# Six batch tiles of 32, 128, 128, 128, 64 and 32 rows in place of seven, with the biases in ScalarE's rectifying or as matmuls of bias rows

## The chip, the cores and the metric

One core of one Trainium2 chip runs the whole program. The metric is device microseconds of one execution. Its engines are TensorE (PE, with its weight loads as PEld), VectorE (DVE), ScalarE (ACT), GpSimd (POOL) and SyncE (SP), each with a queue of its own that is worked in order; they meet by semaphores alone.

## The reference

For 512 batch rows, 26 fields of 8 lookups are read from a table of 125,000 rows of 64 float32 and summed by field. That gives 1664 features a batch row. Three layers with a residual follow, and a sigmoid:

```
feat = emb_table[x].sum(axis=2).reshape(512, 1664)
for w1, b1, w2, b2 in layers:                 # hidden 1024, 1024, 512
    h = relu(feat @ w1 + b1)
    feat = relu(h @ w2 + b2 + feat)
return sigmoid(feat @ lin_w + lin_b)
```

All is float32. The weights w1 of the three layers are 6.8, 6.8 and 3.4 MB; the w2 are as large.

## The kernel before, in words

**Tiles.** `TILES` (L27) cuts the batch into 128, 128, 64, 64, 64, 32 and 32 rows. A tile of m rows has `side` = 128 / m. The activations are the stationary operand and the weights the moving one, so a tile of fewer rows would use only m columns of the array. `product.step` (L517) therefore issues `side` matmuls side by side, each with another share of the weight's columns and another group of m partitions of the sum.

**Gathers.** POOL (L323) issues one indirect DMA for each of the 832 columns of indices, each reading 128 table rows. A chunk of 128 features takes 16 of them in a tile of 128 rows, 8 in one of 64 and 4 in one of 32; there are 13 chunks (`FC`) a tile. They land in the ring `rows` of 80 columns (64 in the last tile); `chunk.after` (L157, L328) makes POOL wait until DVE has summed what the columns held. DVE sums a chunk in `add_rows` (L339). `REDUCED` (L32) says how many chunks of the next tile it sums between the layers of this one; the others come after this tile's last addition.

**Products.** A tile has six, here called p0 to p5: feat @ w1 (p0, p2, p4) and h @ w2 (p1, p3, p5). The w2 stay in SBUF. The w1 are read again for each tile, one slab of 128 rows at a time (512 KB in p0 and p2, 256 KB in p4), by SP (L298) into 6 slots; a slab's load waits on `slabs_used`, which PE raises when it is through with the slab that the slot held. In the last tile the slabs of p2 and p4 go to more homes (`home`, L177): the ring's areas and the rows of w2_0 that are no longer needed.

**From a product to the next.** A product's columns are cut into blocks, each with a PSUM bank `acc` (for p0 of a 64-row tile two of 256 columns, for p0 of a 32-row tile two of 128). ACT copies a finished bank to `by_batch` (L410), PE transposes it into `turned` (`turn`, L479), DVE adds the bias (hidden) or the residual (features) and writes `summed` (`add`, L353), ACT rectifies it into `hidden` or `feat` (L416). PE starts the next product with `HEAD` = 2 chunks of the first block alone, then transposes the last bank of the product before, then goes on. The bias b2 goes into `feat` ahead of the residual's addition: 13 ScalarE instructions (L442), in the last tile one of DVE (L377).

**Bags.** The summed lookups of a tile are transposed by `turn_bags` (L466) in units of 4, 4, 4 and 1 chunks, copied by ACT (L406) and multiplied in p0. A unit is turned one unit ahead.

**The end.** A tile ends with feat @ lin_w (L609), a sigmoid (L454) and the store of its part.

Of the kernel before, what the change touches and what calls it, by code (L numbers as in the profile page):

```python
# [7 lines left out]
ALU = mybir.AluOpType  # L8
# [3 lines left out]
P = 128  # L12
# [14 lines left out]
TILES = [128, 128, 64, 64, 64, 32, 32]  # L27
# [4 lines left out]
REDUCED = {(128, 128): [1, 1, 1, 1, 1, 1], (128, 64): [2, 2, 2, 2, 1, 1], (64, 64): [1, 1, 1, 1, 1, 0],  # L32
           (64, 32): [2, 3, 2, 2, 2, 0], (32, 32): [1, 2, 1, 1, 1, 0]}
REDUCED_AFTER = [REDUCED[pair] for pair in zip(TILES, TILES[1:])] + [[0] * 6]
EARLY = [0] + [sum(r) for r in REDUCED_AFTER[:-1]]

# [4 lines left out]
RING, LAST_RING = 80, 64  # L41
# [4 lines left out]
SLOTS = 6  # L46
SLABS = LAYERS * FC
# [11 lines left out]
class Tile:  # L59
# [3 lines left out]
    def __init__(self, t):  # L63
        self.t, self.m = t, TILES[t]
        self.side = P // self.m
        self.lookups = LOOKUPS // self.side
        self.columns = FPC * self.lookups
        self.last = t == LAST

    def h_blocks(self, n):  # L70
# [27 lines left out]
    def bag_order(self):  # L98
        return list(enumerate(u for u, count in enumerate(BAG_UNITS) for _ in range(count)))

    def slabs(self):
        return [(n, k) for n in range(LAYERS) for k, _ in (self.f_order() if n else self.bag_order())]

    def h_bankwise(self, n):
        return {1: 3, 2: 1, 4: 4 if n else 1}[self.side]

    def f_bankwise(self, n):
        return HC[n] // 2 if self.side == 4 else 4
# [5 lines left out]
def units_before(t, n=0, features=False):  # L114

    at = 0
    for tile in ALL[:t]:
        at += sum(len(tile.h_blocks(i)) + len(tile.f_blocks()) + 1 for i in range(LAYERS))
    tile = ALL[t]
    at += sum(len(tile.h_blocks(i)) + len(tile.f_blocks()) + 1 for i in range(n))  # L120
    return at + (len(tile.h_blocks(n)) if features else 0)


def banks_before(t, n=0, features=False):
    at = 0
    for tile in ALL[:t]:
        at += sum(len(tile.h_blocks(i)) + len(tile.f_blocks()) for i in range(LAYERS))
    tile = ALL[t]
    at += sum(len(tile.h_blocks(i)) + len(tile.f_blocks()) for i in range(n))
    return at + (len(tile.h_blocks(n)) if features else 0)  # L130


def bag_units_before(t):
    return t * len(BAG_UNITS)
# [11 lines left out]
def lay_out_chunks():  # L146
# [16 lines left out]
    return chunks  # L163


CHUNKS = lay_out_chunks()
# [10 lines left out]
def home(tile, i):  # L177

    if not tile.last or i < FC:
        return i % SLOTS  # L180
    ring = [at % SLOTS for at in range(FC - SLOTS, FC)]
    areas = [SLOTS + a for a in range(RING // AREA)]
    w2 = SLOTS + len(areas)
    inner = areas[LAST_RING // AREA:] + ring + areas[:LAST_RING // AREA] + [w2, w2 + 1]
    if i < 2 * FC:
        return inner[i - FC]
    return w2 + 2 + i - 2 * FC


def loads(t, i):  # L190

    slot = home(ALL[t], i)
    return (sum(home(ALL[b], at) == slot for b in range(t) for at in range(SLABS))
            + sum(home(ALL[t], at) == slot for at in range(i + 1)))


def used_before(t, i):

    slot = home(ALL[t], i)
    for b in range(t, -1, -1):  # L200
        for at in reversed(range(i if b == t else SLABS)):
            if home(ALL[b], at) == slot:
                return b * SLABS + at + 1
    return 0
# [7 lines left out]
PARAMS = LIN_W + FC  # L212

# [10 lines left out]
def recommender(nc, idx_d, table_d, consts_d, params_d, lin_b_d, w1_d, w2_d, out_d):  # L224
    with ExitStack() as ctx:
# [9 lines left out]
        feat = sb("feat", [P, FC, P])  # L235
# [10 lines left out]
        sums = {2: consts[:, HALVES:HALVES + P // 2], 4: consts[:, QUARTERS:QUARTERS + P // 4]}  # L246

# [15 lines left out]
        acc = [bank(f"acc{i}") for i in range(QUADS)]  # L263
        turned = [bank(f"turned{i}") for i in range(2)]
        lin_ps = bank("lin_ps")

# [4 lines left out]
        homes = sorted({home(tile, i) for tile in ALL for i in range(SLABS)})  # L271
        slab_in = {slot: sem(f"slab_in{slot}") for slot in homes}
# [10 lines left out]
        residual_ready = sem("residual_ready")  # L283
# [7 lines left out]
        def _(sp):  # L291
# [3 lines left out]
            sp.dma_start(params[:, :], params_d).then_inc(small_in, 16)  # L295
            sp.dma_start(lin_b[:, :], lin_b_d).then_inc(small_in, 16)

            def load(tile, i):  # L298
                n, k = tile.slabs()[i]
                slot = home(tile, i)  # L300
                before = used_before(tile.t, i)
                if before:

                    sp.wait_ge(slabs_used, before)
                if SLOTS <= slot < SLOTS + RING // AREA:

                    early = slot - SLOTS >= LAST_RING // AREA
                    sp.wait_ge(rows_added, LAST * FC if early else len(TILES) * FC)
                elif slot >= SLOTS + RING // AREA and not before:

                    sp.wait_ge(bank_done, banks_before(LAST, 1))
                sp.dma_start(slab_at(slot, HIDDENS[n]), w1_d[n][k * P:(k + 1) * P, :]).then_inc(slab_in[slot], 16)

            for tile in ALL:
                for i in range(SLABS):
                    load(tile, i)
# [6 lines left out]
        def _(pool):  # L323
            pool.wait_ge(first_idx_in, 16)
            for at, chunk in enumerate(CHUNKS):
                if chunk.index == LOADED_FIRST:
# [11 lines left out]
        def _(dve):  # L338
# [14 lines left out]
            def add(unit, u, out, turned_ap, other):  # L353

                dve.wait_ge(unit_turned, unit + 1)
                if u >= 2:

                    dve.wait_ge(unit_ready, unit - 1)
                nc.vector.tensor_tensor(out, turned_ap, other, ALU.add).then_inc(unit_added, 1)  # L359

            dve.wait_ge(small_in, 48)
            for tile in ALL:
                t, m = tile.t, tile.m
                for k in range(EARLY[t], FC):
                    add_rows(t, k)
                done = 0
                for n in range(LAYERS):
                    blocks = tile.h_blocks(n)
                    bias = params[:, B1[n]:B1[n] + HC[n]].unsqueeze(2).to_broadcast([P, HC[n], m])
                    first = units_before(t, n)  # L370
                    for s, b in enumerate(blocks):
                        add(first + s, first + s, by_side(summed[(first + s) % 2], tile, b),
                            by_side(turned[(first + s) % 2], tile, b), of_block(bias, tile, b))
                    if tile.last:

                        dve.wait_ge(bank_done, banks_before(t, n, True))
                        nc.vector.tensor_tensor(feat[:, :, 0:m], feat[:, :, 0:m],  # L377
                                                params[:, B2[n]:B2[n] + FC].unsqueeze(2).to_broadcast([P, FC, m]),
                                                ALU.add).then_inc(residual_ready, 1)
                    for _ in range(REDUCED_AFTER[t][2 * n]):  # L380
                        add_rows(t + 1, done)
                        done += 1

                    dve.wait_ge(residual_ready, t * LAYERS + n + 1)
                    blocks = tile.f_blocks()
                    first = units_before(t, n, True)
                    for s, b in enumerate(blocks):
                        add(first + s, first + s, by_side(summed[(first + s) % 2], tile, b),
                            by_side(turned[(first + s) % 2], tile, b), of_block(feat[:, 0:FC - 1, 0:m], tile, b))
                    u = first + len(blocks)  # L390
                    add(u, u, summed[u % 2][:, 0:m], turned[u % 2][:, 0:m], feat[:, FC - 1, 0:m])
                    for _ in range(REDUCED_AFTER[t][2 * n + 1]):
                        add_rows(t + 1, done)
                        done += 1

        @block.scalar
        def _(act):
# [3 lines left out]
            def copy_bags(tile, u):  # L401
                begin, count = sum(BAG_UNITS[:u]), BAG_UNITS[u]
                unit = bag_units_before(tile.t) + u

                act.wait_ge(bags_turned, unit + 1)
                nc.scalar.activation(feat[:, begin:begin + count, 0:tile.m],  # L406
                                     turned[unit % 2][:, 0:count * tile.m].rearrange("p (k b) -> p k b", k=count),
                                     ACT.Copy).then_inc(bags_copied, 1)

            def copy_bank(bank_index, s, b):  # L410

                act.wait_ge(bank_done, bank_index + 1)
# [252 lines left out]
```

## Time and profile before

| | |
|---|---|
| median of 3 runs | 1122.12 us (1120.85 to 1122.2) |
| the profiled execution's own time | 1120.2 us |
| its span | 1118.4 us |
| mean granted TensorE clock | 0.852 of full |
| PE, PEld busy | 590.7 us (53%), 327.9 us (29%) |
| DVE, ACT busy | 146.2 us (13%), 160.7 us (14%) |
| POOL busy | 785.4 us (70%), 832 gathers |
| HBM read | 164.16 MB, mean 147 GB/s |

The profile is of one execution. Times within it count from the span's start. What is idle on an engine off the path costs nothing, so the rows below are read for when work starts and what it waited for. A matmul of float32 shows as two instructions in the rows. The number before "us" in a row of the timeline is the start, then the duration of the merged stretch, the engine, the line, the operation, its operands and the count; in brackets stands the idle time before it and what ended it.

### The profile page before, as it was taken

The numbers are of one execution on the slowest core, as the hardware profiler recorded it, in microseconds if no ns is written. First come the engines' busy times: TensorE is split into PE (matmuls) and PEld (weight loads), VectorE is DVE, ScalarE is ACT, GpSimd is POOL, SyncE is SP. The second block draws the span as 40 slices with busy tenths as digits, with TensorE's granted clock in tenths as the row PEclk, the third lists the DMA queues.
The fourth block names the chain that finished last, engine by engine and source line by source line (L and its number), as shares of the span: only waits on it lengthen the run. The fifth ranks groups of instructions, "written<-read, shape, count | busy, mean of one in ns | idle before, by whom it ended". The sixth has DMA issues, their size and how long they took to land.

```text
span 1118.4 us, 11071 instructions
## 1 busy us (share of the span) xinstructions
PE 590.7 (53%) x4458; PEld 327.9 (29%) x4458; DVE 146.2 (13%) x209; ACT 160.7 (14%) x480; POOL 785.4 (70%) x836
## 2 busy tenths in 40 slices
PE   0000002025999603005999878832787149876788
PEld 0000001012546301002546544421334024443455
DVE  0101010010111201001112210120112101110111
ACT  0000000000321400000313311310223002221312
POOL 6777777777777777777777777777777777777100
PEclk9999997558999956557999989985899669997879
DMA  9921113115263413113362586542466336578684
GB/s 361 393 63 26 27 26 102 26 31 173 65 195 94 137 27 101 27 26 107 116 205 63 179 269 208 178 138 61 160 215 206 102 116 213 175 271 291 217 346 165
DMA packets 69187, 164.93 MB, mean 147 GB/s; under 512 B 18062, under 2 KB 18192, under 8 KB 69136
## 3 DMA queue, kind: packets, MB, share of 16 engines
q1 hardware_dynamic: 39892, 119.87, 30.0%
q0 software_dynamic: 26624, 27.32, 11.8%
q10 hardware_dynamic: 2620, 17.04, 3.9%
q8 instruction: 35, 0.57, 0.2%
q14 instruction: 16, 0.13, 0.0%
HBM read 164.16 MB, written 0.00 MB: 147 GB/s over the span
## 4 chain that ended last, share of the span: by engine, by line
POOL 53%; PE 19%; issue 19%; DMA 6%; ACT 2%; DVE 1%; SPq 0%; ACTq 0%
POOL rows L332 53%; PE acc L520 16%; DMA slot<-w 5%; PE turned L487 2%; ACT feat L442 1%; DMA rows<-table,idx_all 1%; DVE summed L359 1%; PE turned L476 1%; ACT hidden L419 0%; ACT by_batch L413 0%; DVE bags L348 0%; PE lin_ps L609 0%; ACT feat L419 0%; DMA idx_all<-idx 0%; PE turned L496 0%
## 5 line engine op out<-in xcount | busy, mean ns | idle before, releaser
L332 POOL DMA_INDIRECT rows<-table,idx_all x832 | 785.2, 944 | 255.6 <-issue 252.6
L520 PE MATMUL acc<-slot,feat 128*32 128x128 f32 (+4 forms) x2072 | 269.6, 378 | 36.1 <-DMA slot<-w 31.5
L520 PE MATMUL acc<-w_sb,hidden 128*64 128x416 f32 (+3 forms) x1440 | 244.3, 458 | 18.6 <-ACT hidden L419 18.4
L473 PE MATMUL turned<-consts,bags 128*128 128x128 f32 x26 | 7.2, 415 | 367.6 <-DVE bags L348 367.6
L520 PEld LDWEIGHTS acc<-slot,feat 128*64 128x64 f32 (+2 forms) x2072 | 148.5, 146 | 138.3 <-issue 70.7
L348 DVE TENSOR_REDUCE bags<-rows 128x128 f32<-128x512 f32 (+2 forms) x91 | 97.9, 1096 | 484.6 <-DMA rows<-table,idx_all 484.6
L520 PEld LDWEIGHTS acc<-w_sb,hidden 128*32 128x32 f32 (+2 forms) x1440 | 111.9, 142 | 120.2 <-issue 86.7
L473 PEld LDWEIGHTS turned<-consts,bags 128*128 128x128 f32 x26 | 4.4, 203 | 371.7 <-DVE bags L348 285.6
L406 ACT ACTIVATE feat<-turned 128x256 f32<-128x256 f32 (+4 forms) x28 | 10.3, 369 | 523.5 <-PE turned L473 379.9
L413 ACT ACTIVATE by_batch<-acc 128x416 f32<-128x416 f32 (+4 forms) x94 | 40.7, 433 | 217.5 <-PE acc L520 217.4
L476 PE MATMUL turned<-consts,bags 128*128 128x64 f32 (+1 forms) x130 | 21.5, 314 | 90.0 <-DVE bags L348 90.0
L359 DVE TENSOR_TENSOR summed<-turned,feat 128x384 f32<-128x384 f32 (+4 forms) x75 | 32.6, 435 | 250.5 <-issue 115.9
L442 ACT ACTIVATE feat<-feat,params 128x64 f32<-128x64 f32 (+2 forms) x234 | 60.7, 346 | 0.0
L487 PE MATMUL turned<-consts,by_batch 128*128 128x128 f32 x224 | 44.2, 292 | 10.6 <-ACT by_batch L413 10.2
L419 ACT ACTIVATE feat<-summed 128x384 f32<-128x384 f32 (+4 forms) x75 | 31.8, 425 | 119.6 <-DVE summed L359 118.4
L359 DVE TENSOR_TENSOR summed<-turned,params 128x256 f32<-128x256 f32 (+2 forms) x40 | 17.0, 425 | 234.6 <-PE turned L487 234.6
L476 PEld LDWEIGHTS turned<-consts,bags 128*128 128x128 f32 x130 | 18.9, 222 | 94.7 <-DVE bags L348 92.5
L487 PEld LDWEIGHTS turned<-consts,by_batch 128*128 128x128 f32 x224 | 26.6, 142 | 52.2 <-ACT by_batch L413 28.1
L419 ACT ACTIVATE hidden<-summed 128x256 f32<-128x256 f32 (+2 forms) x40 | 16.7, 416 | 67.0 <-DVE summed L359 67.0
L609 PE MATMUL lin_ps<-feat,params 128*1 128x64 f32 (+2 forms) x182 | 14.1, 227 | 1.5 <-ACT feat L419 1.2
L609 PEld LDWEIGHTS lin_ps<-feat,params 128*1 128x1 f32 x182 | 10.1, 84 | 4.7 <-ACT feat L419 2.3
L496 PE MATMUL turned<-consts,by_batch 128*32 128x64 f32 (+2 forms) x168 | 7.5, 236 | 0.0
(13 smaller groups left out, 24.9 us busy)
## 6 DMA issues: line engine op xcount, KB each, us to landing
slot<-w SPq DMA_DIRECT2D x175, 512.0 KB, 6.5
slot<-w SPq DMA_DIRECT2D x78, 256.0 KB, 4.1
w_sb<-w ACTq DMA_DIRECT2D x2, 6656.0 KB, 38.2
rows<-table,idx_all POOLq DMA_INDIRECT x832, 2.5
w_sb<-w ACTq DMA_DIRECT2D x1, 3328.0 KB, 58.1
w_sb<-w SPq DMA_DIRECT2D x13, 256.0 KB, 7.1
rows<-w SPq DMA_DIRECT2D x5, 512.0 KB, 7.6
w_sb<-w SPq DMA_DIRECT2D x2, 512.0 KB, 4.4
```

What stands on the lines that cost most here:

```text
L332: nc.gpsimd.indirect_dma_start(rows[:, (chunk.begin + g) * DIM:(chunk.begin + g + 1) * DIM], None, table_d, bass.IndirectOffsetOnAxis(ap=i ...
L348: nc.vector.tensor_reduce(bags[:, k, :].rearrange("p (f d) -> p f d", f=FPC), gathered.rearrange("p (f l d) -> p f d l", f=FPC, d=DIM), AX ...
L359: nc.vector.tensor_tensor(out, turned_ap, other, ALU.add).then_inc(unit_added, 1)
L406: nc.scalar.activation(feat[:, begin:begin + count, 0:tile.m], turned[unit % 2][:, 0:count * tile.m].rearrange("p (k b) -> p k b", k=count ...
L413: nc.scalar.activation(by_batch[:, b.first:b.first + b.width], acc[s][:, 0:b.width], ACT.Copy).then_inc(bank_copied, 1)
L419: nc.scalar.activation(out, source, ACT.Relu).then_inc(unit_ready, 1)
L442: last = nc.scalar.activation(feat[:, k, 0:m], feat[:, k, 0:m], ACT.Identity, bias=params[:, B2[n] + k:B2[n] + k + 1])
L473: last = nc.tensor.transpose(out, bag, ident)
L476: last = nc.tensor.matmul(out, bag, sums[tile.side], start=True, stop=True)
L487: last = nc.tensor.transpose(turned[u % 2][:, i * P:(i + 1) * P], by_batch[:, at:at + P], ident)
L520: last = nc.tensor.matmul(acc[s][j * m:(j + 1) * m, 0:blocks[s].width], source[:, order[at][0], 0:m], weights_at(at)[:, column:column + bl ...
L609: last = nc.tensor.matmul(lin_ps[0:1, 0:m], params[:, LIN_W + k:LIN_W + k + 1], feat[:, k, 0:m], start=at == 0, stop=at == FC - 1)
```

## The change

Tiles are now 32, 128, 128, 128, 64 and 32 rows, so six passes over the weights in place of seven; the gathers stay 832. The ring is 64 columns (32 in the last tile), the slots are 7, `summed` is gone. The biases of 128-row tiles go into ScalarE's rectifying, one instruction for each chunk of 128. In the smaller tiles (`small`) they are matmuls: the stationary operand is one column of the identity's first 24 rows, broadcast over the m rows, which picks one of 24 rows of `biases`. These matmuls open each bank. DVE adds only the residual, in place. p0 of a small tile has one bank of its own, one block, and bags turned one at a time. The code for doing a small tile's first product aside another tile's (`aside`) is there, but `ASIDE` is empty, so nothing is interleaved.

```diff
-TILES = [128, 128, 64, 64, 64, 32, 32]
+TILES = [32, 128, 128, 128, 64, 32]
+ASIDE = {}
+REDUCED = {(32, 128): [0, 1, 1, 0], (128, 128): [0, 2, 2, 1], (128, 64): [1, 4, 4, 1], (64, 32): [1, 5, 4, 1]}
-RING, LAST_RING = 80, 64
+RING, LAST_RING = 64, 32
-SLOTS = 6
+SLOTS = 7
...
+        self.small = self.side > 1
+        self.bag_units = [1] * FC if self.small else BAG_UNITS
     def h_blocks(self, n):
         share = HIDDENS[n] // self.side
+        if self.small and n == 0:
+            return [Block(0, share, 0, share // P)]
...
+    def head(self, p):
+        return HEAD if p and len(self.blocks_of(p - 1)) > 1 else 0
...
-        summed = [sb(f"summed{i}", [P, 512]) for i in range(2)]
+        biases = sb("biases", [BIAS_ROWS, QUAD])
+        first_acc = bank("first_acc")
...
+            def add_features(u, features, turned_ap):
+                dve.wait_ge(unit_turned, u + 1)
+                nc.vector.tensor_tensor(features, turned_ap, features, ALU.add).then_inc(unit_added, 1)
...
+            def rectify_hidden(tile, n, s):
+                b, u = tile.h_blocks(n)[s], units_before(tile.t, 2 * n) + s
+                act.wait_ge(unit_turned, u + 1)
+                if tile.small:
+                    last = nc.scalar.activation(of_block(hidden[:, 0:HC[n], 0:tile.m], tile, b),
+                                                by_side(turned[u % 2], tile, b), ACT.Relu)
+                else:
+                    for i in range(b.chunks):
+                        at = B1[n] + b.base + i
+                        last = nc.scalar.activation(hidden[:, b.base + i, :], turned[u % 2][:, i * P:(i + 1) * P],
+                                                    ACT.Relu, bias=params[:, at:at + 1])
+                last.then_inc(unit_ready, 1)
...
-                        for k in range(FC):
-                            last = nc.scalar.activation(feat[:, k, 0:m], feat[:, k, 0:m], ACT.Identity,
-                                                        bias=params[:, B2[n] + k:B2[n] + k + 1])
-                        last.then_inc(residual_ready, 1)
...
+            def add_bias(tile, p, s):
+                n, b, m = p // 2, tile.blocks_of(p)[s], tile.m
+                quad = QUAD if p % 2 else HIDDENS[n] // QUADS
+                for j in range(tile.side):
+                    at = j * QUADS // tile.side * quad + b.first
+                    for column in range(0, b.width, quad):
+                        row = (0 if p % 2 else LAYERS * QUADS) + n * QUADS + (at + column) // quad
+                        width, first = min(b.width, quad), (at + column) % quad
+                        last = nc.tensor.matmul(sum_of(tile, p, s)[j * m:(j + 1) * m, column:column + width],
+                                                ident[0:BIAS_ROWS, row:row + 1].to_broadcast([BIAS_ROWS, m]),
+                                                biases[:, first:first + width], start=column == 0, stop=False)
+                return last
...
+                if tile.small and head:
+                    begun = add_bias(tile, p, 0)
...
+                for i, (at, s) in enumerate(steps):
+                    if i == head:
+                        if p:
+                            turn(tile, p - 1, len(tile.blocks_of(p - 1)) - 1)
+                        if tile.small:
+                            for later in range(1 if head else 0, len(blocks)):
+                                begun = add_bias(tile, p, later)
...
+            def first_product(tile):
+                if not tile.aside:
+                    add_bias(tile, 0, 0)
+                for k in range(tile.aside, FC):
+                    if k in (tile.aside, FC - 1):
+                        turn_bags(tile, k)
+                    if k + 1 < FC - 1:
+                        turn_bags(tile, k + 1)
+                    last = first_step(tile, k, k == FC - 1)
```

## Rows read from the trace of the kernel before

**Rows 1.** What POOL waited for: engine, line, releaser, us in total, times, longest

```profile
POOL rows L332 <- issue: 252.6, 829, 0.3
POOL rows L332 <- DVE bags L348: 0.6, 2, 0.3
```

**Rows 2.** Timeline of POOL, the first gather and the last of 832

```profile
2.79 1.08 POOL L332 DMA_INDIRECT rows<-table,idx_all  x1 [2.33 <-DMA idx_all<-idx]
...
1040.23 0.94 POOL L332 DMA_INDIRECT rows<-table,idx_all  x1 [0.30 <-issue]
```

**Rows 3.** Chain that ended last, by time: the last 64-row tile's last gather and sum

```profile
910.41 6.11 DMA rows<-table,idx_all
916.54 1.03 DVE bags L348
```

**Rows 4.** Timeline of PE, second 128-row tile after its last bag, and into the next tile

```profile
525.34 0.48 PE L473 MATMUL turned<-consts,bags 128*128 128x128 f32 x1 [10.71 <-DVE bags L348]
...
626.03 3.06 PE L520 MATMUL acc<-w_sb,hidden 128*128 128x416 f32 x8 [0.97 <-ACT hidden L419]
630.22 0.55 PE L487 MATMUL turned<-consts,by_batch 128*128 128x128 f32 x3 [1.13 <-ACT by_batch L413]
...
642.64 2.00 PE L476 MATMUL turned<-consts,bags 128*128 128x64 f32 x16
644.57 3.67 PE L520 MATMUL acc<-slot,feat 128*64 128x256 f32 x32
```

**Rows 5.** Timeline of PE, the last 64-row tile, up to the next tile's first instruction

```profile
918.24 6.33 PE L520 MATMUL acc<-slot,feat 128*64 128x256 f32 x40
...
926.03 1.62 PE L520 MATMUL acc<-w_sb,hidden 128*64 128x416 f32 x8 [0.96 <-ACT hidden L419]
...
947.80 1.08 PE L520 MATMUL acc<-slot,feat 128*64 128x256 f32 x8 [1.18 <-DMA slot<-w]
...
980.39 1.62 PE L520 MATMUL acc<-w_sb,hidden 128*64 128x416 f32 x8 [0.72 <-ACT hidden L419]
...
986.50 0.55 PE L487 MATMUL turned<-consts,by_batch 128*128 128x128 f32 x3 [0.49 <-ACT by_batch L413]
...
991.83 1.97 PE L476 MATMUL turned<-consts,bags 128*128 128x32 f32 x16
```

**Rows 6.** Timeline of PE, the two 32-row tiles

```profile
1001.92 0.65 PE L520 MATMUL acc<-slot,feat 128*32 128x128 f32 x16 [1.66 <-DMA slot<-w]
...
1063.16 1.08 PE L476 MATMUL turned<-consts,bags 128*128 128x32 f32 x8
...
1070.04 0.65 PE L520 MATMUL acc<-slot,feat 128*32 128x128 f32 x16 [1.02 <-DMA slot<-w]
...
1079.55 0.47 PE L487 MATMUL turned<-consts,by_batch 128*128 128x128 f32 x1
1080.75 1.93 PE L520 MATMUL acc<-w_sb,hidden 128*32 128x256 f32 x16 [0.73 <-ACT hidden L419]
...
1116.28 0.22 PE L609 MATMUL lin_ps<-feat,params 128*1 128x32 f32 x2 [0.23 <-ACT feat L419]
```

**Rows 7.** Groups by line and shape: count, busy us, mean ns of one, idle before

```profile
L520 PE MATMUL acc<-w_sb,hidden 128*64 128x416 f32 x480 | 89.8, 518 | 10.1 <-ACT hidden L419 10.1
L442 ACT ACTIVATE feat<-feat,params 128x128 f32<-128x128 f32 x78 | 23.3, 386 | 0.0
L520 PE MATMUL acc<-w_sb,hidden 128*32 128x256 f32 x320 | 25.4, 435 | 2.9 <-ACT hidden L419 2.9
L359 DVE TENSOR_TENSOR summed<-turned,params 128x512 f32<-128x512 f32 x8 | 5.5, 691 | 62.2 <-PE turned L487 62.2
L419 ACT ACTIVATE hidden<-summed 128x512 f32<-128x512 f32 x8 | 5.0, 630 | 18.8 <-DVE summed L359 18.8
```

**Rows 8.** Stretches: length, busy us of PE, PEld, DVE, ACT, POOL; granted clock, DMA share, GB/s

```profile
1019.00:1037.00 18.00, 10.36 (x222) 6.75 (x222) 1.43 (x5) 1.69 (x6) 13.71 (x15) 0.74 0.76 263
...
1080.00:1090.00 10.00, 9.13 (x132) 4.87 (x131) 1.50 (x4) 1.44 (x5) 0.00 (x0) 0.71 1.02 404
```

More of the change, by code:

```diff
@@ L133, in bag_units_before @@
 def bag_units_before(t):
-    return t * len(BAG_UNITS)
+    return sum(len(tile.bag_units) for tile in ALL[:t])
 class Chunk:
@@ L295, in _ @@
             sp.dma_start(params[:, :], params_d).then_inc(small_in, 16)
+            sp.dma_start(biases[:, :], biases_d).then_inc(small_in, 16)
             sp.dma_start(lin_b[:, :], lin_b_d).then_inc(small_in, 16)
[L298 to L301, printed above, removed]
+            for i, (t, n, k) in enumerate(USES):
+                slot, before = HOMES[i], used_before(i)
                 if before:
@@ L362, in _ @@
             for tile in ALL:
-                t, m = tile.t, tile.m
-                for k in range(EARLY[t], FC):
+                t, m, feat = tile.t, tile.m, feat_of(tile)
+                for k in range(REDUCED_BEFORE[t], FC):
                     add_rows(t, k)
                 done = 0
[L367 to L380, printed above, removed]
@@ L381, in _ @@
+                for n in range(LAYERS + 1):
+                    for _ in range(REDUCED_IN[t][n]):
                         add_rows(t + 1, done)
                         done += 1
[L384 to L394, printed above, removed]
+                    if n < LAYERS:
+                        u = units_before(t, 2 * n + 1)
+                        for b in tile.f_blocks():
+                            add_features(u, of_block(feat[:, 0:FC - 1], tile, b), by_side(turned[u % 2], tile, b))
+                            u += 1
+                        add_features(u, feat[:, FC - 1], turned[u % 2][:, 0:m])
@@ L401, in copy_bags @@
             def copy_bags(tile, u):
[L402 to L407, printed above, removed]
+                begin, count = sum(tile.bag_units[:u]), tile.bag_units[u]
+                act.wait_ge(bags_turned, bag_units_before(tile.t) + u + 1)
@@ new lines, in first_step @@
+            def first_step(tile, k, stop):
+                use, share = USE[tile.t, 0, k], HIDDENS[0] // tile.side
+                slab = slab_at(HOMES[use], HIDDENS[0])
+                pe.wait_ge(bags_copied, bag_units_before(tile.t) + k + 1)
+                pe.wait_ge(slab_in[HOMES[use]], 16 * loads(use))
+                for j in range(tile.side):
+                    last = nc.tensor.matmul(first_acc[j * tile.m:(j + 1) * tile.m, 0:share], feat_of(tile)[:, k],
+                                            slab[:, j * share:(j + 1) * share], start=False, stop=stop)
+                return last
@@ L517, in step @@
                 def step(at, s):
[L518 removed]
+                    k = order[at][0]
+                    weights = w2[n][:, k, :] if p % 2 else slab_at(HOMES[USE[t, n, k]], HIDDENS[n])
+                    for j in range(side):
                         column = j * share + blocks[s].first
[L520 to L524 removed]
+                        last = nc.tensor.matmul(acc[s][j * m:(j + 1) * m, 0:blocks[s].width], source[:, k],
+                                                weights[:, column:column + blocks[s].width],
+                                                start=at == 0 and not tile.small, stop=at == ends)
+                        if p % 2 and at == s == j == 0 and not tile.small:
@@ L560, in _ @@
+            pe.wait_ge(small_in, 64)
             for n in range(LAYERS):
```

390 lines of the change are left out of this document (206 added, 184 removed).

## The prediction

> **What bounds the kernel now.** I read the chain of waits first. More than half of it is POOL at its gathers, so the next view is what POOL waited for: 829 times 0.3 us for its own issuing, and 0.6 us in all for DVE [rows 1]. The ring never holds it. The gathers run from 2.79 to 1040.23 us [rows 2]: 1037.44 us for 831 steps, 1.2484 us each, whatever PE does beside them. With 832 gathers on both sides of the change this stretch stays, and what can change is when each tile's last bag is there, and the tail behind it.
>
> The third view is PE's timeline from the last large tile on. The last 64-row tile gets its last bag at 917.6 us [rows 3], and then PE has no long wait for a bag any more: this tile runs until 991.83 [rows 5], the first 32-row tile from there to 1063.16, the last one to the end [rows 6]. The last gather, begun at 1040.23, is out long before PE comes to it. So the end is a backlog: from 917.6 on three tiles' work stands in a row, 74.2 + 71.3 + 55.2 us. The first 32-row tile takes 16 us more than the last because it waits for slabs (1.66 us in one of many places [rows 6], 263 GB/s in its p2 [rows 8]); the last one has more homes for them.
>
> **When each tile is ready in the new order.** Tile borders lie after gathers 52, 260, 468, 676, 780 and 832. The last gather of the third 128-row tile starts 260 steps after that of the second one before: PE's restart at 525.34 [rows 4] moves by 324.6 us to 849.9. That tile then took 117.3 us, to 642.64 [rows 4]. Of them the 13 bias instructions of L442 cost some 2.1 us (waits of 0.97 and 1.13 us in p5 [rows 4], where ScalarE was in them); they go. End: about 965.1.
> The 64-row tile's last gather is number 779, at 2.79 + 779 x 1.2484 = 975.3 us. From a 64-row tile's last gather to PE it was 7.2 us before (910.41 to 917.6 [rows 3]); so 982.5. On the other way, PE itself: a bag is turned in 0.25 us and a chunk multiplied in 0.92 us (16 instructions are 8 bags, 32 are 4 chunks [rows 4]); with some 1.1 us of bias rows, 965.1 + 1.1 + 13 x 1.17 = 981.4. The bag comes last, by 1 us. Turning it, copying it and the two chunks still to do take 2.3 us: p0 ends at 984.8. Behind its last bag it had 5 chunks to do before (40 instructions in 6.33 us [rows 5]), because units of 4 are turned a unit ahead.
>
> **The 64-row tile from p0's end.** Before, 924.57 to 991.83 [rows 5]: 67.3 us. Edits:
> - Bias rows. No row shows a matmul over 24 partitions. Lower bound 0 (they fall into waits), upper bound one after another at the full duration of one (518 ns for 416 columns, 435 ns for 256 [rows 7]). I take the rows of the same widths, side by side: 8 instructions in 1.62 us for a w2 product's two blocks [rows 5]. So 1.6 us each in p1, p3, p5, 1.1 in p2, 0.6 in p4: 6.5 us.
> - What they cover. In p3 and p5 the first block's bias goes ahead of PE's wait for the hidden units: 0.96 us in p3, as before p1 [rows 5], and twice 0.72 in p5, of which the first stands in [rows 5]. The first block's bias hides 0.8 of it in p3. Covered: 2.3 us.
> - p0 in one block: ScalarE copies 512 columns and PE turns four chunks, all after the last matmul, where before half was done two steps later. Before 1.5 us to p1, and 0.44 for the other turn. Now copy 0.85, turn 0.6, bias 1.6 (rectifying lies under it): 3.1 against 1.9, of which 1.6 is in the first item; net -0.4.
> - A seventh slot takes one slab's time from each waiting product. Five waits in p2 sum to 2.7 us, the longest 1.18 [rows 5]; one slab each 1.46 us there (0.8 for 256 KB, half the bytes with a little more): -1.5 and -0.8. The cover that remains is thin.
> - L442 gone: the wait of 0.49 us in p5 [rows 5].
> - DVE's step for hidden units gone: already in the covered waits, nothing more.
> Sum: 67.3 + 6.5 - 2.3 - 0.4 - 2.3 - 0.5 = 68.3. End 1053.1.
>
> **The last 32-row tile.** Before, 1063.16 to 1118.4 [rows 6], 55.2 us; its p0 16.4 of them. Its bags are there: last gather 1040.23, plus 7 us, plus DVE's two sums. p0 loses four waits for ScalarE's copies of a unit (0.37 us each; now a bag is copied under the chunk before it) and one slab's wait (1.02 [rows 6]), and gets 0.8 us of bias rows: 16.4 - 1.4 - 1.0 + 0.8 = 14.8. From p0's end, 38.8 us: bias rows of 0.9 in p1, p3, p5, 0.5 in p2, 0.3 in p4 (16 instructions of 256 columns take 1.93 at the lower clock [rows 6]), 3.5 us; covered 0.73 before p1 [rows 6], 0.3 in p2, 0.7 and 0.4 in p5: 2.1 us. So 38.8 + 1.4 = 40.2. End of the span: 1053.1 + 14.8 + 40.2 = 1108.1. The execution's own time lies 1.8 above its span, so 1109.9 against 1120.2. The median of the runs shown is 1.9 above the profiled execution: 1111.8, and I give 1111.5.
>
> **Costed at nothing, and the cover.** (1) The first 32-row tile and the 128-row ones: each is done long before the next tile's last bag (a 128-row tile has 260 us of gathers ahead and needs 117), so seven passes made six saves nothing there; the saving is that one pass less stands in the tail. (2) ScalarE's rectifying in four instructions of 386 ns (1.54 us) in place of DVE 691 and ACT 630 ns [rows 7]: +0.2 us a block in 128-row tiles, under 1 us up to 965.1; if it were more than 1 us, it would push the 64-row tile. (3) The shorter ring. POOL's first gather of the last tile waits until DVE has summed chunk 10 of the 64-row tile, and DVE comes to that only after the third 128-row tile's last addition, about 963. The gather is due at 976.6; if that tile were over 13 us late, each further us would be lost. Elsewhere the margin is 4 chunks of 20 us. (4) The load of `biases`, one small DMA on SP behind the indices, hidden by the first bag's 65 us. (5) 4 of the 11 chunks that DVE sums inside the 64-row tile come ahead of its last additions; they land by 1031, p5's first turn is about 1043.
>
> **Rivals.**
> *Slab stream.* The last tile now follows a 64-row tile, as the slow 32-row one did. Its p0 had six waits like that of 1.66 us [rows 6], 0.5 to 1.7 us each and 5.4 us in all, and p2 may start short as well, since seven slots are refilled while p0 runs. Against it: the seventh slot, and 404 GB/s at full load [rows 8]. Price 3 to 6 us: 1116.
> *Stops at each bias group.* A full-height product next to a 24-partition matmul may have to run out first. Price by rows: a matmul takes 518 ns on its own but comes every 0.2 us in a stream, so 0.3 us a stop, two stops a group, 20 groups behind p0 of the 64-row tile, half of them under a wait: 6 us, 1117.5. The Trainium skill, TensorEngine Tiling (Array Packing), Key Properties, says that changing the tiling mode, not just the tile, drains the engine; no row here shows it for row groups, as all products before are 128 partitions high. By that rule this rival is what happens.
> *Bias rows one after another* (the other side). If the side-by-side form does not hold for a broadcast stationary operand, they cost their own durations: in the 64-row tile 24 x 0.518 + 16 x 0.4, in the last 68 x 0.4 or so, some 45 us in place of 10. That gives 1145. It decides from the point where the groups cost twice what I take, 20 us for both tiles: then 1121.5. For it: the form is not in the trace. Against it: nothing in it depends on the height.
> The Trainium skill, TensorE: Matmul & The Clock Gate, Why this matters for your kernels, has a single matmul of 32 partitions take as long as one of 128, with the gain in concurrency; no run here shows it yet.
> *All cover.* Bias rows fall wholly into slab and ScalarE waits (-6), and the slab waits go (-3): 1102.
> *The ring holds POOL* (3 above): above 1122 only if the 128-row tile is over 20 us late.
>
> **The numbers.** Forecast 0.53, slab stream 0.15, stops 0.10, all cover 0.15, one after another 0.05, ring 0.02. A measurement can tell 0.2% (2.2 us) from no change. The first four end below 1119.9 except for their edges: faster 0.89, same 0.04, slower 0.07. Range 1102 to 1119.5: from all cover to the worse of stops; the cases left out are the two slow ones and the edges.
>
> **What would show it.** Right: POOL's gathers end at 1040 with no waits for DVE; PE starts the 64-row tile near 965 and waits for its last bag near 982; the last tile's first bag is turned near 1053; span 1108. Wrong: PE idle before bias groups, or 8 bias instructions in over 2 us (stops, one after another); waits for slots above 5 us in the last p0 (slab stream); a POOL wait for L348 after 976 us (ring); the third 128-row tile ending past 970.

## The result and the profile after

The changed kernel takes 1110.35 us (median of 4 runs, 1109.61 to 1112.74) against 1121.48 for the kernel before: ratio 0.9897, 95% interval 0.9878 to 0.9916. The forecast was 1111.5 us, 1102 to 1119.5. The profiled execution took 1109.61 us, with a span of 1107.6 us.

The first view is what POOL waited for, as in [rows 1].

```profile
POOL rows L401 <- issue: 252.3, 828, 0.3
POOL rows L401 <- DMA idx_all<-idx: 3.1, 1, 3.1
POOL rows L401 <- DVE bags L417: 0.9, 3, 0.3
```

The gathers are as they were. The first begins at 3.57 us for 2.79, since the indices landed later, and the last 1.1 us later than before [rows 2]:

```profile
1041.33 0.94 POOL L401 DMA_INDIRECT rows<-table,idx_all  x1 [0.31 <-issue]
```

The ring of 64 columns never holds POOL. The next view is PE's timeline, from the third 128-row tile's last bag to the 64-row tile's p1, as in [rows 4, 5].

```profile
850.91 0.47 PE L540 MATMUL turned<-consts,bags 128*128 128x128 f32 x1 [9.75 <-DVE bags L417]
...
963.97 2.35 PE L705 MATMUL lin_ps<-feat,params 128*1 128x128 f32 x20
966.24 1.08 PE L573 MATMUL first_acc<-biases,consts 24*64 24x256 f32 x8
967.26 0.66 PE L538 MATMUL turned<-consts,bags 128*128 128x64 f32 x4
...
980.38 1.08 PE L586 MATMUL first_acc<-slot,feat 128*64 128x512 f32 x4
981.38 0.43 PE L538 MATMUL turned<-consts,bags 128*128 128x64 f32 x2
981.75 1.94 PE L586 MATMUL first_acc<-slot,feat 128*64 128x512 f32 x8
983.62 0.43 PE L538 MATMUL turned<-consts,bags 128*128 128x64 f32 x2
984.37 1.08 PE L586 MATMUL first_acc<-slot,feat 128*64 128x512 f32 x4 [0.31 <-ACT feat L452]
986.14 0.66 PE L552 MATMUL turned<-consts,by_batch 128*128 128x128 f32 x4 [0.70 <-ACT by_batch L460]
986.73 1.61 PE L573 MATMUL acc<-biases,consts 24*64 24x416 f32 x8
988.27 10.00 PE L626 MATMUL acc<-w_sb,hidden 128*64 128x416 f32 x56
```

PE goes from the 128-row tile into the 64-row tile without a pause, and never waits for a sum of its lookups. The last of them was done at 983.01, 0.6 us before PE turned it (timeline of DVE):

```profile
981.96 1.05 DVE L417 TENSOR_REDUCE bags<-rows 128x128 f32<-128x512 f32 x1 [12.11 <-DMA rows<-table,idx_all]
```

p0 ends at 985.45 (984.37 + 1.08). The 8 bias instructions take 1.61 us for 416 columns, just as 8 of a product did [rows 5], and the product follows at 988.27 with nothing idle between. The same view of the rest:

```profile
1011.59 1.08 PE L626 MATMUL acc<-slot,feat 128*64 128x256 f32 x8 [1.19 <-DMA slot<-w]
...
1039.22 2.13 PE L626 MATMUL acc<-slot,feat 128*64 128x128 f32 x24 [0.18 <-DMA slot<-w]
...
1041.76 0.91 PE L573 MATMUL acc<-biases,consts 24*64 24x416 f32 x4
1042.60 1.62 PE L626 MATMUL acc<-w_sb,hidden 128*64 128x416 f32 x8
...
1053.53 0.63 PE L573 MATMUL first_acc<-biases,consts 24*32 24x256 f32 x8
...
1064.19 0.64 PE L586 MATMUL first_acc<-slot,feat 128*32 128x256 f32 x8 [0.26 <-ACT feat L452]
1065.47 0.64 PE L586 MATMUL first_acc<-slot,feat 128*32 128x256 f32 x8 [0.64 <-DMA slot<-w]
1066.04 0.41 PE L538 MATMUL turned<-consts,bags 128*128 128x32 f32 x2
1066.74 0.64 PE L586 MATMUL first_acc<-slot,feat 128*32 128x256 f32 x8 [0.29 <-ACT feat L452]
1067.88 0.44 PE L552 MATMUL turned<-consts,by_batch 128*128 128x128 f32 x2 [0.50 <-ACT by_batch L460]
1068.25 1.40 PE L573 MATMUL acc<-biases,consts 24*32 24x256 f32 x16
```

The last tile starts at 1053.53, its p0 ends at 1067.4. So the tail reads 19.2 us (p0 of the 64-row tile), 68.1 (its rest), 13.9 (last p0) and 40.2 (the rest to 1107.6).

One thing stood in none of the forecast's terms: TensorE's granted clock. The stretches below are of the changed kernel (PE, PEld, DVE, ACT, POOL busy; then the granted clock, DMA share and GB/s), and after them of the kernel before. Full is 2.4 GHz, and 0.50 is the lower level, 1.2 GHz.

```profile
966.00:1068.50 102.50, 95.43 (x721) 43.40 (x723) 11.00 (x25) 17.31 (x55) 57.67 (x62) 1.00 0.66 230
1068.50:1075.50 7.00, 7.00 (x88) 3.77 (x84) 0.00 (x0) 0.24 (x1) 0.00 (x0) 0.51 1.03 408
1075.50:1107.00 31.50, 28.83 (x686) 19.35 (x678) 2.73 (x9) 6.54 (x22) 0.00 (x0) 1.00 0.53 198
```

```profile
917.60:1003.50 85.90, 72.25 (x658) 38.84 (x658) 10.60 (x28) 21.80 (x72) 64.88 (x69) 0.97 0.62 206
1003.50:1014.50 11.00, 8.41 (x106) 4.43 (x110) 0.92 (x3) 1.70 (x8) 8.26 (x10) 0.53 1.03 386
...
1027.50:1038.00 10.50, 6.70 (x93) 3.69 (x97) 0.32 (x2) 0.86 (x3) 7.80 (x9) 0.51 0.81 280
...
1051.50:1058.50 7.00, 5.66 (x65) 2.61 (x69) 0.62 (x2) 3.34 (x15) 0.00 (x0) 0.51 0.66 226
...
1072.00:1086.00 14.00, 12.62 (x148) 8.30 (x152) 1.08 (x3) 1.54 (x6) 0.00 (x0) 0.51 1.02 401
```

Four stretches before, 42.5 us with 33.4 us of PE work in them, were at the lower level nearly throughout; now it is one of 7 us. Another 4.4 us of PE work at that level lay right behind the last bag before, from 917.6 to 922.0. Three of the four old stretches (20.8 us of work) lie in the first 32-row tile, which is no longer there. Work at 1.2 GHz takes up to twice as long as at 2.4, so up to 10.4 of that tile's 71.3 us were this; in the last tile it was up to 6.3.

This matters for the cause. The first 32-row tile took 71.3 us in the tail; at the head, its 52 gathers put the later tiles' bags 52 x 1.2484 = 64.9 us later, so by this sum moving it gains 6.4 us. Without its stretches at the lower clock it would have taken between 61 and 71 us, and moving it would have gained anything from 6.4 us to less than nothing. In the first stretch the loads ran at the full DMA share (1.03), where a faster PE would have waited longer for slabs, so the true part of the clock there is smaller than half the work. How the gain divides into slab waits and clock, no run separates.

### The profile page after: what moved, and what is told of

It is laid out like the page before. It is cut to its first block, busy times and chain, and to the rows that moved or that the text cites. A ratio compares the mean times of both kernels' runs of the same rounds, so it can differ in the third digit from the quotient of the medians.

```text
span 1107.6 us, 9237 instructions
## 1 busy us (share of the span) xinstructions
PE 598.6 (54%) x3689; PEld 317.4 (29%) x3689; DVE 127.1 (11%) x150; ACT 123.5 (11%) x361; POOL 785.7 (71%) x836
## 4 chain that ended last, share of the span: by engine, by line
POOL 48%; PE 26%; issue 16%; another core or an unknown queue 6%; DMA 4%; ACT 1%; DVE 1%; SPq 0%; ACTq 0%
POOL rows L401 48%; PE acc L626 18%; DMA slot<-w 3%; PE first_acc L586 3%; PE turned L552 2%; PE acc L573 2%; PE turned L538 1%; PE lin_ps L705 0%; ACT by_batch L460 0%; DVE bags L417 0%; ACT hidden L473 0%; PE first_acc L573 0%; DMA rows<-table,idx_all 0%; DVE feat L425 0%
## 5 line engine op out<-in xcount | busy, mean ns | idle before, releaser
L626 PE MATMUL acc<-w_sb,hidden 128*128 128x416 f32 (+3 forms) x1280 | 248.0, 470 | 5.2 <-ACT hidden L473 5.2
L626 PE MATMUL acc<-slot,feat 128*32 128x128 f32 (+4 forms) x1100 | 229.9, 422 | 15.0 <-DMA slot<-w 14.5
L540 PE MATMUL turned<-consts,bags 128*128 128x128 f32 x39 | 10.5, 407 | 414.3 <-DVE bags L417 414.3
L417 DVE TENSOR_REDUCE bags<-rows 128x128 f32<-128x1024 f32 (+2 forms) x78 | 96.2, 1252 | 527.5 <-DMA rows<-table,idx_all 527.5
L626 PEld LDWEIGHTS acc<-slot,feat 128*128 128x128 f32 (+2 forms) x1100 | 118.0, 159 | 107.5 <-issue 87.5
L425 DVE TENSOR_TENSOR feat<-turned,feat 128x384 f32<-128x384 f32 (+4 forms) x72 | 32.2, 447 | 450.5 <-PE turned L552 412.4
L488 ACT ACTIVATE feat<-feat,params 128x128 f32<-128x128 f32 x117 | 38.7, 391 | 71.3 <-DVE feat L425 71.3
L586 PE MATMUL first_acc<-slot,feat 128*32 128x256 f32 (+1 forms) x260 | 35.9, 533 | 3.1 <-ACT feat L452 2.4
L473 ACT ACTIVATE hidden<-turned,params 128x128 f32<-128x128 f32 x60 | 17.5, 368 | 26.8 <-PE turned L552 26.8
L538 PE MATMUL turned<-consts,bags 128*128 128x32 f32 (+1 forms) x78 | 18.6, 331 | 0.0
L573 PE MATMUL acc<-biases,consts 24*32 24x256 f32 (+5 forms) x184 | 18.4, 417 | 0.0
```

The costliest lines, as they stand in the source:

```text
L417: nc.vector.tensor_reduce(bags[:, k, :].rearrange("p (f d) -> p f d", f=FPC), gathered.rearrange("p (f l d) -> p f d l", f=FPC, d=DIM), AX ...
L425: nc.vector.tensor_tensor(features, turned_ap, features, ALU.add).then_inc(unit_added, 1)
L473: last = nc.scalar.activation(hidden[:, b.base + i, :], turned[u % 2][:, i * P:(i + 1) * P], ACT.Relu, bias=params[:, at:at + 1])
L488: last = nc.scalar.activation(feat[:, k], feat[:, k], ACT.Relu, bias=params[:, B2[n] + k:B2[n] + k + 1])
L538: last = nc.tensor.matmul(out, bag, sums[tile.side], start=True, stop=True)
L540: last = nc.tensor.transpose(out, bag, ident)
```

## The experiments

Ratios are to the kernel before on the same chip, with 95% intervals; the changed kernel has 0.9897. Line numbers of an experiment's rows are a few off those of the changed kernel. Spans are of one execution each, and of other chips, so where span and ratio differ the ratio counts. New pairs of neighbouring tiles get entries of their own in `REDUCED`.

**The order, or the form?** Two kernels swap one for the other.

```diff
 # e1: the changed kernel
-TILES = [32, 128, 128, 128, 64, 32]
+TILES = [128, 128, 64, 64, 64, 32, 32]
 # e2: the kernel before
-TILES = [128, 128, 64, 64, 64, 32, 32]
+TILES = [32, 128, 128, 128, 64, 32]
```

> The changed kernel with the old tiles of 128, 128, 64, 64, 64, 32, 32 rows; all else of the change stays (bias rows, bags one at a time in small tiles, seven slots, short ring). Theory: order and form each shorten the tail, and they overlap. Here the last 64-row tile's bags are ready at about 918.5 us; p0 ends 1.5 us after (before: 7 us after, five chunks were left), then 68 us as measured in the changed kernel, then a 32-row tile between others of about 70 (71.3 before), then the last of 54.1: span 1112 to 1114, ratio to before 0.994 to 0.996. Rival 'order only': span 1118, ratio 1.000. Rival 'form only' (bias path, seventh slot): 1108, ratio 0.990.

> The kernel before with tiles of 32, 128, 128, 128, 64, 32 rows and nothing else of the change (6 slots, ring of 80 columns, biases on ScalarE and VectorE, bags in units of 4, 4, 4, 1). Theory: the 64-row tile restarts when its last bag is there, about 982.5 to 983.5, has five chunks left (7 us), then the 67.3 and 55.2 us of the trace before: span 1111.9 to 1113, ratio 0.994 to 0.995. 'Order only': 1108, 0.990. 'Form only': 1118, 1.000.

e2, the new order alone: 0.9942 (0.9923 to 0.9962), as the theory had it, span 1115.3, 2.3 us over its range and far from the 1108 of 'order only'. e1, the form alone: 1.0027 (1.0009 to 1.0045), span 1118.2. The theory had 0.994 to 0.996: it falls for e1, whose span is that of 'order only'. The form gains nothing in the old order, and 0.45% on top of the new one. In its trace p0 ends at 917.9, 2 us ahead of the expectation; then come 72.8 us (68.1 in the changed kernel), 70.8 and 56.7 (54.1). The stretch from there:

```profile
918.40:990.80 72.40, 67.18 (x490) 31.19 (x494) 8.41 (x22) 10.23 (x25) 44.72 (x48) 0.94 0.51 171
```

Granted clock 0.94 for 1.00: PE had waited bag by bag before, and the lower level lasted until 927: 9 us, of which up to 4.5 are lost. It came back at 1022 to 1039.5, 1049 to 1056.5 and 1077 to 1083.5. The median of e1's runs, 1125.81, lies 5.8 us above the profiled one; of those longer executions there is no trace.

The form left the lower clock where it was, and the new order took it away. Counted in each trace from the end of the 64-row tile's p0 to the end, it takes some 41 us in the kernel before, 39 in e1 and, with the old tail too, 37 and 48 in e3 and e9 below; with the new tail it takes 7 us in the changed kernel, 7 in e2 and 3 in e4.

In e2 PE came early to the 64-row tile and waited. Its timeline of PE:

```profile
982.67 0.69 PE L476 MATMUL turned<-consts,bags 128*128 128x64 f32 x2 [4.24 <-DVE bags L348]
983.28 7.10 PE L520 MATMUL acc<-slot,feat 128*64 128x256 f32 x40
```

Five chunks behind the last bag, 7.10 us for the 6.33 of [rows 5], at the lower clock until 988.9: p0 ends at 990.4, 4.9 us after the changed kernel's. The last p0 takes 16.0 us for 13.9. Those 7.0 us are most of the 7.7 between the two spans.

**The tail, or one pass less?**

```diff
 # e3, e4: the changed kernel
-TILES = [32, 128, 128, 128, 64, 32]
+TILES = [128, 128, 128, 64, 32, 32]          # e3
+TILES = [32, 128, 64, 64, 128, 64, 32]       # e4
```

> The changed kernel with tiles of 128, 128, 128, 64, 32, 32 rows: six passes over the weights as in the changed kernel, but 64, 32, 32 at the end as before. Theory (the tail decides): as the old order in the new form, span 1112 to 1114, ratio 0.994 to 0.996. Rival 'one pass less decides': as the changed kernel, 1108, ratio 0.990.

> The changed kernel with tiles of 32, 128, 64, 64, 128, 64, 32 rows: seven passes as before, but 128, 64, 32 at the end as in the changed kernel. Theory (the tail decides): as the changed kernel, span 1107 to 1109, ratio 0.990. Rival 'one pass less decides': 4 us or more above the changed kernel, 1112 or more, ratio 0.994 or more.

e3, six passes with the old tail: 1.0029 (1.0013 to 1.0045), span 1123.0. e4, seven passes with the new tail: 0.9905 (0.9881 to 0.9929), span 1108.1. e4 came as the theory had it. The count of passes decides nothing that these intervals show. The tail does. e3 missed its range by 9 us, upwards, and agrees with e1 in its ratio, as it should with the same tail.

**What held POOL in the old order.** In e1 POOL waited once for long for DVE (timeline of POOL):

```profile
990.45 0.94 POOL L402 DMA_INDIRECT rows<-table,idx_all  x1 [13.59 <-DVE bags L418]
```

```diff
 # e9: e1 with
-RING, LAST_RING = 64, 32
+RING, LAST_RING = 64, 64
```

> The old order in the new form once more, with the last tile's ring at all 64 columns in place of 32. In the run with 32 POOL was held for 13.6 us by VectorE's sums in the last tile. Theory A (that stall is not on the path, since PE came to the last tile late anyway; the lost gain is TensorE's clock after waiting bag by bag): POOL's wait goes and the time stays, ratio 1.001 to 1.004. Rival (the short ring ate the gain): ratio 0.994 to 0.997.

1.0029 (1.0017 to 1.0041), span 1122.8. The ratio is in the theory's range, but its premise failed: POOL's wait did not go, it was 15.2 us. So the last tile's limit was not what held it, and the run does not test the rival. It is the wait that the prediction described for the ring: the next tile's gathers stand behind sums that DVE does only after this tile's last addition. From 991 us on, none of PE's waits in e1 is for a bag (the largest are slabs, 9.8 us in p2 and p4), so by its trace that stall is off the path. No run took it away.

**The bias rows.**

```diff
 # e5
-BIAS_ROWS = 2 * LAYERS * QUADS
+BIAS_ROWS = P
 # e6: in add_bias, the same matmul again, adding
+                        for again in range(2):
 # e11: no add_bias for odd p; DVE, ahead of a small tile's residual
+                            dve.wait_ge(bank_done, banks_before(t, 2 * n + 1))
+                            nc.vector.tensor_tensor(feat, feat,
+                                                    params[:, B2[n]:B2[n] + FC].unsqueeze(2).to_broadcast([P, FC, m]),
+                                                    ALU.add).then_inc(residual_ready, 1)
```

> The changed kernel with the table of bias rows padded by zeros to 128 partitions, so that the bias matmuls are as high as all the others (same count, same columns). Theory: the height costs nothing, neither by itself nor by a stop at the change of height; span 1107 to 1108.5, as the changed kernel. Rival 'stops at each bias group': 2 to 6 us faster, 1102 to 1105.

> The changed kernel with each bias matmul of the small tiles issued twice, so that their biases count double in the output. Theory: the bias rows run side by side and lie on PE's path nearly in full, since what they cover is already covered by the first: by the changed kernel's timeline 1.0 us in p0 and 6.8 in p1 to p5 of the 64-row tile, 4.8 in the last tile, 12.6 in all, less up to 2.5 that the slab waits take: span 1118 to 1120. Rival 'all cover': 1108 to 1111. Rival 'one after another': 1140 or more.

> The changed kernel with b2 of the small tiles added into the features by one VectorE instruction a layer, ahead of the residual (as the last tile of the kernel before had it), and no bias rows in p1, p3, p5. Theory: 4.9 us of bias rows go from the 64-row tile and 3.1 from the last, and 3 to 4 us come back as waits for the hidden units that they lay over: 4 to 5 us faster, span 1102.5 to 1104. Rival 'all cover': 1107 to 1108.

e5: 0.988 (0.986 to 0.9899), span 1107.6, the changed kernel's to the tenth, and the ratio not to be told from 0.9897. But equal spans are not equal stages. At p2 of the 64-row tile the two timelines of PE are, e5 first:

```profile
998.42 1.62 PE L626 MATMUL acc<-w_sb,hidden 128*64 128x416 f32 x8
999.86 0.60 PE L573 MATMUL acc<-biases,consts 128*64 128x256 f32 x4
1000.29 1.03 PE L626 MATMUL acc<-slot,feat 128*64 128x256 f32 x8
```

```profile
998.67 1.62 PE L626 MATMUL acc<-w_sb,hidden 128*64 128x416 f32 x8
1000.22 0.65 PE L573 MATMUL acc<-biases,consts 24*64 24x256 f32 x4
1000.80 1.08 PE L626 MATMUL acc<-slot,feat 128*64 128x256 f32 x8
```

From the product's start to the bias rows it is 1.44 us at full height and 1.55 with 24 partitions, and from there to the next product 0.43 and 0.58. The same some 0.1 us shows at nearly every join of bias rows and a product (0.75 and 0.84 us for 4 instructions of 416 columns), and not where the bias rows stand next to a transpose. So there is a small stop at the change of height between two products, by these joins some 2 us in both tiles together. e5 saved it and lost it again: its waits for slabs and rows of w2_0 behind p0 were 6.0 us for 3.3, more than its lower clock gave back (some 3 us of it for 7). The span could not show this; the theory 'the height costs nothing' hit its range and was not quite right.

e6, in which the biases of the small tiles count double: span 1127.5, 19.9 us more, ratio 1.0041 (1.0011 to 1.0071), 1.4% above the changed kernel's. Its executions spread from 1120.5 to 1145.2 us, so the size is rough. The theory had 1118 to 1120, with 12.6 us of extra work at full clock. The stages grow by 0.5, 8.6 (the 64-row tile's rest, 76.7), 1.3 and 9.5 us. That is the extra work and 14.5 us more at the lower clock (990 to 994, 1079 to 1086, 1099.5 to 1110 where the changed kernel has 7 us), which is up to 7.3 us. So the rows do lie on PE's path, side by side, and here more work in the tail cost more than itself. e11: 0.9853 (0.9836 to 0.9871), span 1104.2; the theory had 4 to 5 us less, 1102.5 to 1104. The span is 3.4 us less, of which 1.0 stands ahead of p0's end, where the edit changes nothing; by the ratios it is 0.44%, some 5 us. Its timeline of PE at the start of p5, where 0.91 us of bias rows stood at 1041.76 above:

```profile
1041.40 1.62 PE L636 MATMUL acc<-w_sb,hidden 128*64 128x416 f32 x8 [0.37 <-ACT hidden L478]
```

The wait is back, at 0.37 us, not the 0.72 of [rows 5]: the hidden units no longer pass through DVE. But the slab waits of the 64-row tile's p4 rose from 0.2 to 2.2 us, and took part of the rest.

**The slots.**

```diff
 # e7, e8 (and e12 = e8 with e11)
-SLOTS = 7
+SLOTS = 6                                    # e7, with one row more of w2_0 as a home in the last tile
+SLOTS = 8                                    # e8, with one row less, and feat1 and y given up for the space
```

> The changed kernel with 6 slots for the slabs (one more slab of the last tile's p2 has its home in a row of w2_0). Theory: one slab's time comes back in each product of the tail that waits: 1.5 us in the 64-row tile's p2, 0.8 in its p4, 1.3 in the last p0: span 1110.5 to 1111.5. Rival 'the seventh slot does nothing, the rate of the loads is the bound': 1107 to 1108.5.

> The changed kernel with 8 slots; the place comes from the second feature buffer, which no tile uses, and from the row for the sigmoid's output, which goes into the buffer of copied banks. Theory: of the 2.5 us of slab waits in the 64-row tile's p2 1.5 go, and of the 0.8 after it all: span 1105 to 1106.5. Rival 'rate of the loads': 1107 to 1108.5.

> The same with eight slots. Theory: as the run before it or 1 to 2 us less, since the products are shorter by the bias rows and the slab waits longer: span 1101 to 1103. Rival 'rate of the loads': equal to the run before it.

e7: 0.9961 (0.9945 to 0.9977), span 1115.1: the seventh slot is worth 7.5 us (by the ratios 0.64%, some 7), not 3 to 4. The 64-row tile's rest grew by 3.9, the last p0 by 1.5, what follows by 2.2. Waits for slabs in PE's products rose from 2.7 to 6.9 us (slots and w2_0 rows together), in p0 from 0.6 to 1.3, and the lower clock took 11.5 us for 7:

```profile
1011.89 5.60 PE L626 MATMUL acc<-slot,feat 128*64 128x256 f32 x32 [1.96 <-DMA slot<-w]
```

```profile
1011.50:1015.50 4.00, 3.61 (x18) 2.05 (x20) 0.42 (x1) 0.00 (x0) 3.08 (x4) 0.57 1.03 391
```

The lower clock sets in with the wait of 1.96 us. e8: 0.9878 (0.9856 to 0.9899), not to be told from 0.9897, where the theory had 1105 to 1106.5; in its profiled execution (span 1109.6) the product waits for slots are 2.5 us for 2.7: the eighth slot did not take them away, and the lower clock took 10.5 us (1040 to 1050.5) of the 64-row tile's p5, behind a slab wait of 1.08 us and with PE busy throughout, in place of 7 in the last tile: up to 1.8 of the 2.0 us between the spans. With b2 on VectorE (e12) it is 0.9825 (0.9808 to 0.9842), the lowest ratio here: 1104.78 us, where the kernel before took 1125.36 on that chip. Its interval overlaps that of e11, and the profiled execution (span 1106.6) lies above the theory's 1101 to 1103, so what the eighth slot adds is not shown.

**The work ahead of the last bag.**

```diff
 # e10: the changed kernel
-BAG_UNITS = [4, 4, 4, 1]
+BAG_UNITS = [4, 4, 1, 1, 1, 1, 1]
```

> The changed kernel with bags in units of 4, 4, 1, 1, 1, 1, 1 in the 128-row tiles too, so that two chunks in place of five are left behind such a tile's last bag. Theory: the third 128-row tile ends 5.6 us earlier, about 960.5, and the 64-row tile then waits for its own last bag at 982.5 to 983.5: its p0 ends at 985, as now, and the end moves by less than 1 us: span 1106.5 to 1108. Rival 'PE's chain from the third large tile on sets the end': 5 us faster, 1102.

0.9945 (0.9931 to 0.9959), span 1117.6: slower, which neither side expected, by 10 us between the two profiled executions and by 0.48%, some 5 us, by the ratios, which compare on one chip. The 128-row tile did end 4.9 us earlier, and PE did wait for the bag. Timeline of PE, then stretches:

```profile
983.48 0.69 PE L538 MATMUL turned<-consts,bags 128*128 128x64 f32 x2 [4.71 <-DVE bags L417]
984.48 1.97 PE L586 MATMUL first_acc<-slot,feat 128*64 128x512 f32 x4 [0.31 <-ACT feat L452]
```

```profile
981.50:995.50 14.00, 11.01 (x32) 3.88 (x34) 1.45 (x2) 1.42 (x3) 10.64 (x12) 0.51 0.41 132
...
1090.50:1101.00 10.50, 10.50 (x126) 5.08 (x122) 0.00 (x0) 1.11 (x4) 0.00 (x0) 0.51 0.65 237
```

The matmul at 984.48 takes 1.97 us where its like took 1.08 in the changed kernel. PE idled 4.7 us, and from 981.5, within that wait, the clock was at 1.2 GHz for 14 us; later for 10.5 more. PE's work in these is 21.5 us, in the changed kernel's one stretch 7.0: half the difference is 7.3 us. By stage, p0 of the 64-row tile ends 1.0 us later, its rest takes 4.4 more, the last p0 0.5 and what follows 4.1, of which 2.2 are waits for slabs in the last p2. The Trainium skill, TensorE: Matmul & The Clock Gate, section Loop structure matters more than you think, has a long wait for a DMA before a matmul send the engine cold, so that the matmul runs cold. This trace agrees, with its 1.97 for 1.08 us behind 4.7 us of waiting.

## Why the prediction came out right, and where its steps missed

- **Gathers fixed, tail decides.** Right: in the changed kernel too POOL hardly waits for anything but its own issuing (0.9 us for DVE), and e3 and e4 show by ratio that the tail decides.
- **The third 128-row tile, end 965.1.** 966.2. PE's restart was 1.0 us later (850.91 for 849.9), with the later gathers; the tile took 115.3 us for 115.2. Of the two waits in p5 that were to go, that of 1.13 us went and that of 0.97 is still 0.72; shorter waits for hidden units made up for it.
- **The 64-row tile's bag comes last, by 1 us.** Wrong, though it cost only 0.65 us: PE came last. A chunk with its bag took 1.37 us, not 1.17, which had been read from rows where bags and chunks are not mixed; the sum was done at 983.0, the turn began at 983.62. In e5, where the tile began 0.8 us earlier, PE did wait for it, 0.61 us. Behind the last bag stands one chunk, not two: turn, copy and chunk took 1.8 us for 2.3. p0's end was put at 984.8 and came at 985.45.
- **Its rest, 68.3.** 68.1. The bias rows are 6.8 us of PE's work (6.5 were put down), side by side. The waits for ScalarE in p3 and p5 are gone, as forecast. The seventh slot left 2.5 us of slab waits in p2, where 1.2 should have stayed, and took 1.6 us in p4, where 0.8 was put down: 1.74 us in the line below, of before, are 0.18 at 1039.22 above. In the sum the two largely cancel, which was luck. Taken out (e7) the slot was worth 7.5 us in the whole tail, against 3.3 in the sum, so this term was mis-sized. The waits are not additive: in e7 a wait of 1.96 us brought the lower clock, and the later products waited for slabs too.

```profile
974.21 2.02 PE L520 MATMUL acc<-slot,feat 128*64 128x128 f32 x24 [1.74 <-DMA slot<-w]
```

- **The last tile.** p0 13.9 (14.8), the rest 40.2 (40.2). The rest was taken over from before with 6.5 us at the lower clock in it (1079.5 to 1086), and the changed kernel has 7 us at the same place (1068.5 to 1075.5). That it recurred was luck, worth up to 3 us. p0 was taken over with 7.5 us at the lower clock (1072 to 1079.5), which it has no longer, up to 3 us; that the term was still only 0.9 too high means that its other parts were some 2 us too low, luck again. A chunk with its bag takes 0.91 us at full clock, 13 of them 11.8, before bias rows and waits.
- **Why the first 32-row tile was slow.** The prediction put the 16 us over the last one to slabs alone. The lower clock took up to 10.4 us of the one and up to 6.3 of the other, so up to 4.1 of the 16. The step was incomplete, and the clock stood in no term of the forecast, although it went from some 45 us behind the last bag to 7. It did not enter the sum, since the tile went whole; it bears on why moving the tile pays.
- **Costed at nothing.** The first tiles: confirmed by e4. ScalarE's chunkwise rectifying: the wait for hidden units in a 128-row tile's p1 went down, 0.37 us for 0.58, where 0.2 more was put down. The ring: no wait. The prediction asked what a later 128-row tile would cost; an earlier one was the case missed, as e10 shows: the tile ended 4.9 us earlier and the kernel was slower.
- **Rivals.** Slab stream: one wait of 0.64 us in the last p0 for 5.4. Stops: there are some, of about 0.1 us where 0.3 was priced, some 2 us in all for 6 (e5). The Trainium skill, TensorEngine Tiling (Array Packing), Key Properties, has a change of tiling mode drain the engine. The traces agree where bias rows of 24 partitions meet a product of 128: 0.58 us to the next product for the 0.43 at full height. One after another: 8 instructions in 1.61 us. All cover: refuted by e6 and e11. Ring: POOL waits in the old tails alone, by e1's trace off the path.

## What to carry to other kernels

When a fixed stream of gathers paces a kernel, cost a new tiling from the arrival of each tile's last input, then add the stages that stand behind it; the count of passes is worth nothing where they are covered. Ahead of a tail that is bound by TensorE, work that keeps it busy until the last input lands can be worth more than being early: in e10 4.7 us idle brought 14 us at the lower clock, up to 5.5 of them lost. A price taken from one trace carries its clock with it, so read the granted clock of each stretch before moving its duration elsewhere. And two equal spans can hide a saving and a loss, so compare the stages too.

## What the runs showed of the hardware

Matmuls of 24 partitions took as long as those of 128 (1.61 and 1.62 us for 8 of 416 columns), also with a broadcast column as the stationary operand, and ran side by side in groups of m columns. Where they met a product of 128 partitions there was a stop of some 0.1 us in each direction (1.55 for 1.44 us, 0.58 for 0.43). The clock fell to 1.2 GHz not only behind long waits: in the changed kernel it fell at 1068.5 us, after p0 of the last tile, in which PE was busy 12.6 of 13.9 us, with waits of 0.26, 0.64, 0.29 and 0.50 us in the last 5 us before, and stayed there for 7 us while PE was busy throughout. In e6 it fell at 990 us behind waits of 0.31 and 0.70 us, and in the changed kernel it held behind the same two (984.37 and 986.14 above). What lets it fall in the one and not in the other was not tried.
